# An attention block and nine experts on eight cores: relative sums spilled and returned in two transfers each, the second norm in four parcels, the first normalisation ahead of the last turned copy

## The chip, the cores and the metric

The kernel runs on one Trainium2 chip, on all 8 of its cores. Each core takes 2 of the 16 sequences; the cores exchange nothing. The metric is device time in microseconds (us) of the slowest core. The engines of a core are TensorE (PE, matrix products), VectorE (DVE), ScalarE (ACT), GpSimd (POOL) and SyncE (SP), which here only issues transfers. The transfers run on 16 DMA engines per core.

## The reference

```python
x = _layernorm(x + attention(x))          # x: 16 sequences, 256 tokens, 128 channels; 16 heads of 8
x = _layernorm(x + experts(x))

# attention
q, k, v = split(x @ Wattn + battn)
att = q k^T / sqrt(8) + einsum('bhtd,tsd->bhts', q, embk[rel])    # rel[t, s] = t - s, causal
att = softmax(where(causal, att, -inf))
y1 = einsum('bhts,bhsd->bhtd', att, v)
y2 = einsum('bhts,tsd->bhtd', att, embv[rel])                     # the relative sums
return (y1 + y2) @ Wproj + bproj

# experts: a shared one and 8 routed ones, the best 2 per token by sigmoid(x @ Wr.T + rb)
_expert = silu(x @ Wg.T) * (x @ Wu.T) @ Wd.T
```

## The kernel before

All of it is one program, written out by hand in the order of each engine; nothing is scheduled by a planner. What an engine does stands in its own block (`block.sync`, `block.gpsimd`, `block.tensor`, `block.scalar`, `block.vector`), and semaphores order them. `n` (or `m`) is the core's batch, 0 or 1.

In the attention half, PE makes scores of 16 tokens at a time (`scores`), DVE their maxima (`maxima`), ACT the exponentials (`exps`). PE turns the probabilities in groups of four blocks (`turn`, L747), and ACT or DVE copies each turned group from PSUM (`turned`, DVE L1139). `BY_DVE` says which groups DVE copies; those with slot `None` come behind the last scores. `content` (L763) makes y1 of them and `relative` (L783, L787) y2.

Both results need another layout, channels on partitions, and get it by way of DRAM, through SP's queue. y1 is spilled by `spill_y1` (L486) and returned by `back_y1` (L490); the reciprocals of the softmax sums are spilled (L494) and spread (L500). The relative sums y2 are spilled by `spill_y2` (L507), 32 partitions to a transfer, and returned by `back_y2` (L516) in pieces of 8 numbers, which `own_windows` picks. Batch 1's follow batch 0's on the same queue, each behind its waits. Two of the transfers read DRAM with these shapes, where D is 8, H 16 and T 256:

```python
# by_channel(n), read by back_y1
ap=[[T, D], [32 * T, H], [1, T]]
# spread_rden(n), destination rden[n], 128 partitions
rdend[n].unsqueeze(0).broadcast_to([D, H, T])
```

`normalise(n)` (L448, L451) adds y1 and y2 and divides by the sums, on DVE for batch 0 and on POOL for batch 1. It waits for all four returns of y2. `project_out(n)` on PE (L806) takes its result. Then DVE runs `first_norm_step`, 12 steps: the residual (L1165), statistics (L66, L70), small operations for the root (L72 to L91) and the normalised rows (L99). PE turns those rows (`turn_rows`, L813), ACT and DVE split them in two halves of 16 bits (`rows_hi`, `rows_lo`), and the experts' up-projections start.

In the expert half PE alternates `up` (L906 to L908) and `down` (L930 to L933). Per unit ACT does a silu (L1055) and a high part (L1061), DVE the product (`hidden`, L1260) and the weighted sum (`add`, L1275), POOL the low part (L621). POOL's order has `normalise(1)` behind its seventh low part. PE's order has `project_out(1)` in the expert number PROJECT_AT = 5 of batch 0 and `turn_rows(1)` in number TURN_AT = 8. The steps of the second norm lie between DVE's products and sums: `between(n, slot)` is called in three slots per expert, and from slot 17 on does two steps in each of six slots.

`invert(1)` (L1157) makes the reciprocals of batch 1's sums, which PE turns (`turn_sums`, L793) behind its contents of y1.

Of the kernel before, what the change touches and what calls it, by code (L numbers as in the profile page):

```python
# [24 lines left out]
P = 128  # L25
EPS = 1e-5
H = 16
# [75 lines left out]
def attention_and_experts(nc, x, first, Wkv, xT1, bv, Wp, bp, ekrows, evrows, Wup, Wdn, WrT, rb,  # L103
# [8 lines left out]
    B, T, C = x.shape  # L112
    D = C // H
# [24 lines left out]
    with ctx:  # L138
# [106 lines left out]
        Z2_ROW = H * 2 * 4 * 8  # L245
# [5 lines left out]
            src = y1d[n][0, 0, 0:1]  # L251
            return bass.AP(tensor=src.tensor, offset=src.offset, ap=[[T, D], [32 * T, H], [1, T]])

        def own_windows(n, a, half):

            src = y2d[n][2 * a, 4 * 8 * half:4 * 8 * half + 1]
            return bass.AP(tensor=src.tensor, offset=src.offset, ap=[[2 * 4 * 8, D * H], [D * Z2_ROW + 8, 8], [1, 8]])

        def by_window(y):

# [183 lines left out]
        def normalise(ops, eng, n):  # L444

            eng.wait_ge(y1_back[n], 32)
            eng.wait_ge(y2_back[n], 4 * 16)
            ops.tensor_tensor(turned_windows(yT2[n]), by_window(yT1[n]), turned_windows(yT2[n]),  # L448
                              ALU.add).then_inc(ysum_done[n], 1)
            eng.wait_ge(ysum_done[n], 1)  # L450
            ops.tensor_tensor(by_window(yT1[n]), turned_windows(yT2[n]), by_window(rden[n]),  # L451
                              ALU.mult).then_inc(yT_done[n], 1)
# [4 lines left out]
        def _(sp):  # L457
# [44 lines left out]
            def spill_y2(n):  # L502
                y_out_wait(sp, n, 2)
                y_out_wait(sp, n, 3)
                for quad in range(4):
                    at = slice(32 * quad, 32 * quad + 32)
                    sp.dma_start(y2d[n][quad, 0:32 * Z2_ROW].rearrange("(p f) -> p f", p=32),  # L507
                                 z2[at, :, :, :].rearrange("p h w j -> p (h w j)")).then_inc(y2_spill[n][quad // 2], 16)

            def back_y2(n):  # L510

                for a in range(2):
                    sp.wait_ge(y2_spill[n][a], 32)
                    for half in range(2):
                        at = P * a + T // 4 * half
                        sp.dma_start(yT2[n][:, at:at + T // 4].rearrange("p (w j) -> p w j", j=8),  # L516
                                     own_windows(n, a, half)).then_inc(y2_back[n], 16)

            def load_xb(n):
                sp.dma_start(xb[n][:, :, :], x[n].rearrange("(i p) c -> p i c", p=P)).then_inc(xb_in[n], 16)  # L520
# [46 lines left out]
        @block.gpsimd  # L567
        def _(pool):

            for base, width in ((0, P), (PB[G // 2], 2 * P)):  # L570
                by_group = prob[:, base:base + G // 2 * width].rearrange("p (g w) -> p g w", w=width)
                for part in range(2):
                    g = part * G // 4
                    nc.gpsimd.memset(by_group[:, g:g + G // 4, width - P + 8 * g + 16:width], 0.0).then_inc(prob_zeroed, 1)

            def residual(n):

                pool.wait_ge(xb_in[n], 16)
                nc.gpsimd.tensor_tensor(xpb[n][:, :, :], xb[n][:, :, :],
                                        bp_bc[:, :].unsqueeze(1).broadcast_to([P, 2, C]), ALU.add).then_inc(xpb_done, 1)  # L580

            def split_weights(i, hi, lo):

                pool.wait_ge(w32_in[i], 16)
                nc.gpsimd.tensor_copy(hi, w32[:, i % 2, :]).then_inc(w_hi_done, 1)
                pool.wait_ge(w_hi_done, i + 1)
                nc.gpsimd.tensor_tensor(lo, w32[:, i % 2, :], hi, ALU.subtract).then_inc(w_lo_done, 1)  # L587

            def load_weights(i, src):

                if i >= 2:
                    pool.wait_ge(w_lo_done, i - 1)
                pool.dma_start(w32[:, i % 2, :], src).then_inc(w32_in[i], 16)  # L593

            pool.wait_ge(k_spread_in, 4 * 16)
            pool.wait_ge(q2rep_in[1], 16)
            pool.wait_ge(ev_in, 16)
            for w in range(2):
                load_weights(w, Wup[:, w, :, :].rearrange("p e i -> p (e i)"))
            pool.wait_ge(bp_in, 16)  # L600
            residual(0)
            pool.wait_ge(q2_done, 2 + len(PIECES))
            split_weights(0, wuph[:, 0, :, :].rearrange("p e i -> p (e i)"),
                          wupl[:, 0, :, :].rearrange("p e i -> p (e i)"))
            pool.wait_ge(router_in, 3 * 16)
            nc.gpsimd.tensor_copy(wrh[:, :], wr32[:, :]).then_inc(wr_done, 1)
            residual(1)
            pool.wait_ge(wr_done, 1)
            nc.gpsimd.tensor_tensor(wrl[:, :], wr32[:, :], wrh[:, :], ALU.subtract).then_inc(wr_done, 1)
            split_weights(1, wuph[:, 1, :, :].rearrange("p e i -> p (e i)"),  # L610
                          wupl[:, 1, :, :].rearrange("p e i -> p (e i)"))

            pool.wait_ge(y2_back[0], 4 * 16)
            load_weights(2, Wdn.rearrange("p e a c -> p (e a c)"))
            pool.wait_ge(x1_done, 2)
            split_weights(2, wdnh[:, :, :, :].rearrange("p e a c -> p (e a c)"),
                          wdnl[:, :, :, :].rearrange("p e a c -> p (e a c)"))

            def low(n):
                pool.wait_ge(hi_done, n + 1)  # L620
                nc.gpsimd.tensor_tensor(hidl[n % KEPT][:, :], hid[n % HELD][:, :], hidh[n % KEPT][:, :],  # L621
                                        ALU.subtract).then_inc(lo_done, 1)

            for n in range(B * UNITS):
                low(n)
                if n == 2 * PROJECT_AT - 4:
                    normalise(nc.gpsimd, pool, 1)
# [329 lines left out]
        def _(act):  # L957
# [30 lines left out]
            def take_y(n, i):  # L988
                y_ready_wait(act, n, i)
                if i == 0:  # L990
                    if n:
                        act.wait_ge(y1_spill[n - 1], 16)
                    nc.scalar.activation(z1[:, 0:2, :], bank(0, n)[:, :], ACT.Copy).then_inc(y_out_a, 1)
                else:
                    if n:
                        for half in range(2):
                            act.wait_ge(y2_spill[n - 1][half], 32)
                    j0 = 4 * (i - 2)
                    nc.scalar.activation(z2[:, :, :, j0:j0 + 4].rearrange("p h w j -> p j w h"),
                                         y_bank(i, n)[:, :].rearrange("p (j w h) -> p j w h", j=4, w=8),  # L1000
                                         ACT.Copy).then_inc(y_out_a, 1)
# [78 lines left out]
        def _(dve):  # L1080
# [60 lines left out]
            def take_y(n, i):  # L1141
                y_ready_wait(dve, n, i)
                if i == 1:
                    if n:
                        dve.wait_ge(y1_spill[n - 1], 16)
                    nc.vector.tensor_copy(z1[:, 2:4, :], bank(1, n)[:, :].rearrange("p (j t) -> p j t", j=2)).then_inc(y_out_v, 1)
                else:
                    if n:
                        for half in range(2):
                            dve.wait_ge(y2_spill[n - 1][half], 32)  # L1150
                    j0 = 4 * (i - 2)
                    nc.vector.tensor_copy(z2[:, :, :, j0:j0 + 4].rearrange("p h w j -> p j w h"),
                                          y_bank(i, n)[:, :].rearrange("p (j w h) -> p j w h", j=4, w=8)).then_inc(y_out_v, 1)

            def invert(n):
                dve.wait_ge(exp_done, (n + 1) * PAIRS)
                nc.vector.reciprocal(sums[n][:, :], sums[n][:, :]).then_inc(rden_done, 1)  # L1157
# [80 lines left out]
            for o in range(2, PAIRS):  # L1238
                maxima(1, o)
                if o == 2:  # L1240
                    take_y(0, 3)
                for i in BY_DVE[1]:
                    if SLOT[1][i] == o:
                        turned(1, i)
            for i in BY_DVE[1]:
                if SLOT[1][i] is None:
                    turned(1, i)
            invert(1)
            normalise(nc.vector, dve, 0)
            for step in range(LayerNorm.STEPS + 2):  # L1250
                first_norm_step(0, step)
            take_y(1, 1)
            rows_lo(0)
            take_y(1, 3)
# [56 lines left out]
            def between(n, slot):  # L1311
# [7 lines left out]
                    rank_step(c, at - 4)  # L1319
                if c == 0:  # L1320
                    first = at - (3 * PROJECT_AT + 2)
                    if 0 <= first < 6:
                        for step in range(2 * first, min(2 * first + 2, LayerNorm.STEPS + 2)):
                            first_norm_step(1, step)
                    if at == 3 * TURN_AT:
                        rows_lo(1)
# [95 lines left out]
```

## Time and profile before

| | |
|---|---|
| runs of the kernel before | 120.89, 122.07, 125.32 us; median 122.07 |
| profiled execution | 120.84 us |
| its span on the slowest core (core 1) | 119.2 us |
| spans of the 8 cores | 114.7 to 119.2 us |
| PE / DVE / ACT / POOL busy | 85% / 70% / 56% / 43% of the span |
| chain that ended last | PE 60%, DVE 13%, issue 10%, DMA 8% |

Times in the rows are microseconds from the first instruction of the core. "SPq" is SP's own queue, and "issue" is time in which an engine waited for nothing that the profile shows. A row "A <- B" in the list of waits says that A stood idle until B had ended. In the table of stretches the DMA share is the mean busy share of the core's 16 DMA engines, and PEclk is the granted clock of PE, as a part of full speed.

### The profile page before, as it was taken

How to read it: one execution, taken by the hardware profiler on the slowest of the kernel's cores; microseconds unless marked ns; L12 is line 12 of the kernel's file. 1: busy time of each engine (PE TensorE's matmuls, PEld its weight loads, DVE VectorE, ACT ScalarE, POOL GpSimd, SP SyncE). 2: the span in 40 equal slices, each digit the busy share in tenths (PEclk: the TensorE clock that was granted, in tenths of full speed). 3: DMA queues.
4: the chain of work that ended last, by engine and by line, in shares of the span. 5: the costliest groups of instructions: out<-in, count | busy, mean ns of one | idle time of the engine just before them, and what ended most of it. 6: DMA issues, size and time to landing. Idle time of an engine off the chain costs nothing.

```text
span 119.2 us, 4253 instructions; the slowest of 8 cores (114.7 to 119.2 us)
## 1 busy us (share of the span) xinstructions
PE 100.8 (85%) x1378; PEld 81.0 (68%) x1378; DVE 83.2 (70%) x236; ACT 67.1 (56%) x236; POOL 51.4 (43%) x59
## 2 busy tenths in 40 slices
PE   5779959896969938999997999996993899999920
PEld 5575639795836616767765667895992799999810
DVE  5165498989877402469565653788699679999962
ACT  4110238798867306099896241879261785866740
POOL 7100000000006049999410069988942655774800
PEclk9999999999999999999999999999999999999999
DMA  2763544289961999271538115762000000000101
GB/s 51 168 44 44 131 114 113 54 210 220 335 175 25 263 367 319 54 225 11 36 58 343 14 59 169 205 47 15 5 0 5 5 0 0 0 5 3 49 3 44
DMA packets 17766, 11.90 MB, mean 100 GB/s; under 512 B 11216, under 2 KB 16720, under 8 KB 17104
## 3 DMA queue, kind: packets, MB, share of 16 engines
q1 hardware_dynamic: 17312, 8.08, 30.0%
q0 software_dynamic: 432, 3.54, 8.7%
q8 instruction: 12, 0.20, 0.7%
q14 instruction: 10, 0.08, 0.3%
HBM read 8.76 MB, written 2.85 MB: 97 GB/s over the span
## 4 chain that ended last, share of the span: by engine, by line
PE 60%; DVE 13%; issue 10%; DMA 8%; SPq 2%; ACT 2%; POOL 1%; DVEq 1%; ACTq 0%; POOLq 0%
PE TB L747 7%; PE S L763 4%; PE S L724 4%; DMA wkv<-in_Wkv 4%; PE S L783 3%; PE TB L783 3%; PE S L713 3%; DMA y2d<-z 2%; PE S L930 2%; PE TB L906 2%; PE S L726 2%; PE TB L908 2%; DMA yT<-y2d 2%; PE TB L907 2%; PE TB L787 2%
## 5 line engine op out<-in xcount | busy, mean ns | idle before, releaser
L978 ACT ACTIVATE prob<-S,nmax 128x256 f32<-128x256 f32 (+15 forms) x64 | 23.4, 387 | 10.4 <-DVE nmax L1131 10.1
L621 POOL TENSOR_TENSOR quads<-qbd,quads 128x256 f16<-128x256 f32 x36 | 23.8, 675 | 11.4 <-ACT quads L1061 11.1
L1131 DVE TENSOR_REDUCE nmax<-S 128x2 f32<-128x512 f32 (+15 forms) x32 | 13.7, 435 | 10.0 <-PE S L729 10.0
L1061 ACT ACTIVATE quads<-qbd 128x256 f16<-128x256 f32 x36 | 14.9, 414 | 6.2 <-DVE qbd L1260 5.7
L747 PE MATMUL TB<-ident,prob 128*128 128x128 f32 x96 | 15.2, 281 | 1.5 <-ACT prob L978 1.2
L593 POOL DMA_DIRECT2D w<-in_Wup x2 | 1.3, 628 | 32.4 <-DMA evw<-in_evrows 32.4
L978 ACT ACTIVATION_READ_ACCUMULATOR prob<-S,nmax 128x1 f32 x64 | 13.9, 218 | 0.0
L906 PE MATMUL TB<-xTh,wuph 128*128 128x256 f16 x44 | 12.0, 273 | 0.0
L908 PE MATMUL TB<-xTh,wupl 128*128 128x256 f16 x44 | 12.0, 273 | 0.0
L907 PE MATMUL TB<-xTl,wuph 128*128 128x256 f16 x44 | 12.0, 272 | 0.0
L747 PEld LDWEIGHTS TB<-ident,prob 128*128 128x128 f32 x96 | 10.1, 141 | 2.7 <-issue 2.5
L930 PE MATMUL S<-wdnh,quads 128*128 128x128 f16 x64 | 11.6, 219 | 0.2
L933 PE MATMUL S<-wdnh,quads 128*128 128x128 f16 x64 | 11.6, 219 | 0.0
L932 PE MATMUL S<-wdnl,quads 128*128 128x128 f16 x64 | 11.6, 219 | 0.0
L1055 ACT ACTIVATE qbd<-TB 128x256 f32<-128x256 f32 x22 | 8.2, 375 | 4.9 <-PE TB L908 4.4
L724 PE MATMUL S<-ekh,q 128*128 128x144 f16 (+8 forms) x64 | 10.1, 213 | 0.5 <-DVE q L1118 0.5
L1260 DVE TENSOR_TENSOR qbd<-qbd,TB 128x256 f32<-128x256 f32 x22 | 9.0, 411 | 1.7 <-ACT qbd L1055 1.4
L1275 DVE SCALAR_TENSOR_TENSOR qbd<-S,weight,qbd 128x128 f32<-128x128 f32 x32 | 9.6, 340 | 0.4 <-PE S L933 0.4
L726 PE MATMUL S<-ekl,q 128*128 128x144 f16 (+8 forms) x64 | 9.9, 211 | 0.0
L587 POOL TENSOR_TENSOR wupl<-w,wuph 128x2304 f16<-128x2304 f32 x2 | 9.3, 4631 | 0.3
L986 ACT ACTIVATE pt<-TB 128x512 f32<-128x512 f32 x13 | 7.9, 608 | 2.4 <-PE TB L747 2.4
L1139 DVE COPY pt<-TB 128x512 f32<-128x512 f32 x11 | 7.6, 689 | 1.6 <-PE TB L747 1.5
(154 smaller groups left out, 274.4 us busy)
## 6 DMA issues: line engine op xcount, KB each, us to landing
w<-in_Wup POOLq DMA_DIRECT2D x2, 1152.0 KB, 9.2
w<-in_Wdn POOLq DMA_DIRECT2D x1, 1152.0 KB, 5.5
q2rep<-qd SPq DMA_DIRECT2D x1, 1024.0 KB, 8.6
evw<-in_evrows SPq DMA_DIRECT2D x1, 1024.0 KB, 11.3
y1d<-z SPq DMA_DIRECT2D x2, 512.0 KB, 5.8
y2d<-z SPq DMA_DIRECT2D x8, 128.0 KB, 2.5
q2rep<-qd SPq DMA_DIRECT2D x1, 512.0 KB, 5.3
quads<-q_by_channel SPq DMA_DIRECT2D x4, 64.0 KB, 3.0
```

Source lines behind the costliest of these rows:

```text
L621: nc.gpsimd.tensor_tensor(hidl[n % KEPT][:, :], hid[n % HELD][:, :], hidh[n % KEPT][:, :], ALU.subtract).then_inc(lo_done, 1)
L724: nc.tensor.matmul(out_[:, s0:W2], qr, ekh[:, off + s0:off + W2], start=False, stop=False, skip_group_check=True)
L726: nc.tensor.matmul(out_[:, s0:W2], qr, ekl[:, off + s0:off + W2], start=False, stop=False, skip_group_check=True)
L747: last = nc.tensor.transpose(TB[i % 3][:, P * j:P * j + P], prob[:, at:at + P], ident[:, :])
L906: nc.tensor.matmul(b, wh, xh, start=(w == 0), stop=False, skip_group_check=True)
L907: nc.tensor.matmul(b, wh, xl, start=False, stop=False, skip_group_check=True)
L908: end = nc.tensor.matmul(b, wl, xh, start=False, stop=True, skip_group_check=True)
L930: nc.tensor.matmul(o, hh, wdnh[:, e, half, :], start=(half == 0 and i == 0), stop=False, skip_group_check=True)
L932: nc.tensor.matmul(o, hh, wdnl[:, e, half, :], start=False, stop=False, skip_group_check=True)
L978: last = nc.scalar.activation(prob[:, PB[g]:PB[g] + W2], bank(o, n)[:, 256 * a:256 * a + W2], ACT.Exp, bias=nmax[:, g:g + 1], accum_out=su ...
L1061: nc.scalar.activation(hidh[n % KEPT][:, :], hid[n % HELD][:, :], ACT.Copy).then_inc(hi_done, 1)
L1131: nc.vector.tensor_reduce(nmax[:, 2 * j:2 * j + 2], bank(o, n)[:, :].rearrange("p (a w) -> p a w", a=2)[:, :, 0:W2], AX.X, ALU.max, negate ...
```

## The change

Four things are changed. (1) The spill of the relative sums is two transfers of 64 partitions instead of four of 32; since the four blocks in DRAM lie 32 * Z2_ROW + 32 numbers apart, the destination of one transfer has the shape 2 x 32 x 1024. (2) The return is two transfers of 16 windows per partition instead of four of 8. The counts that wait for them follow. (3) DVE's `normalise(0)` stands ahead of its last turned copy, and `invert(1)` between the second and the third step of the first norm. (4) The second norm's steps come in four slots of three steps instead of six of two.

```diff
-        def own_windows(n, a, half):
+        def own_windows(n, a):
 
-            src = y2d[n][2 * a, 4 * 8 * half:4 * 8 * half + 1]
-            return bass.AP(tensor=src.tensor, offset=src.offset, ap=[[2 * 4 * 8, D * H], [D * Z2_ROW + 8, 8], [1, 8]])
+            src = y2d[n][2 * a, 0:1]
+            return bass.AP(tensor=src.tensor, offset=src.offset,
+                           ap=[[2 * 4 * 8, D * H], [4 * 8, 2], [D * Z2_ROW + 8, 8], [1, 8]])
...
-            eng.wait_ge(y2_back[n], 4 * 16)
+            eng.wait_ge(y2_back[n], 2 * 16)
...
-                for quad in range(4):
-                    at = slice(32 * quad, 32 * quad + 32)
-                    sp.dma_start(y2d[n][quad, 0:32 * Z2_ROW].rearrange("(p f) -> p f", p=32),
-                                 z2[at, :, :, :].rearrange("p h w j -> p (h w j)")).then_inc(y2_spill[n][quad // 2], 16)
+                for a in range(2):
+                    at = slice(64 * a, 64 * a + 64)
+                    sp.dma_start(y2d[n][2 * a:2 * a + 2, 0:32 * Z2_ROW].rearrange("q (p f) -> q p f", p=32),
+                                 z2[at, :, :, :].rearrange("p h w j -> p (h w j)")).then_inc(y2_spill[n][a], 16)
...
                 for a in range(2):
-                    sp.wait_ge(y2_spill[n][a], 32)
-                    for half in range(2):
-                        at = P * a + T // 4 * half
-                        sp.dma_start(yT2[n][:, at:at + T // 4].rearrange("p (w j) -> p w j", j=8),
-                                     own_windows(n, a, half)).then_inc(y2_back[n], 16)
+                    sp.wait_ge(y2_spill[n][a], 16)
+                    sp.dma_start(yT2[n][:, P * a:P * a + P].rearrange("p (s w j) -> p s w j", s=2, j=8),
+                                 own_windows(n, a)).then_inc(y2_back[n], 16)
...
-            pool.wait_ge(y2_back[0], 4 * 16)
+            pool.wait_ge(y2_back[0], 2 * 16)
...
+            normalise(nc.vector, dve, 0)
             for i in BY_DVE[1]:
                 if SLOT[1][i] is None:
                     turned(1, i)
-            invert(1)
-            normalise(nc.vector, dve, 0)
             for step in range(LayerNorm.STEPS + 2):
                 first_norm_step(0, step)
+                if step == 1:
+                    invert(1)
...
                     first = at - (3 * PROJECT_AT + 2)
-                    if 0 <= first < 6:
-                        for step in range(2 * first, min(2 * first + 2, LayerNorm.STEPS + 2)):
+                    if 0 <= first < 4:
+                        for step in range(3 * first, 3 * first + 3):
                             first_norm_step(1, step)
```

SP's queue, batch 0, before: from the spill of the reciprocals to the last return of the relative sums (z is the tile of either result, y1d and y2d are the buffers in DRAM, yT what comes back).

```order
L494 DMA rdend<-sums_turned 32x16x8 [waits sums_out]
L486 DMA y1d<-z 128x4x256 [waits y_out_by_scalar,y_out_by_vector]
L500 DMA rden<-rdend 128x1x256 [waits rden_spill0]
L490 DMA yT_0<-y1d 128x1x256 [waits y1_spill0]
L507 DMA y2d<-z 32x1024 [waits y_out_by_scalar,y_out_by_vector]
L507 DMA y2d<-z 32x1024 x3
L516 DMA yT_0<-y2d 128x8x8 [waits y2_spill0_0]
L516 DMA yT_0<-y2d 128x8x8
L516 DMA yT_0<-y2d 128x8x8 [waits y2_spill0_1]
L516 DMA yT_0<-y2d 128x8x8
```

The same place in the changed kernel.

```order
L495 DMA rdend<-sums_turned 32x16x8 [waits sums_out]
L487 DMA y1d<-z 128x4x256 [waits y_out_by_scalar,y_out_by_vector]
L501 DMA rden<-rdend 128x1x256 [waits rden_spill0]
L491 DMA yT_0<-y1d 128x1x256 [waits y1_spill0]
L508 DMA y2d<-z 2x32x1024 [waits y_out_by_scalar,y_out_by_vector]
L508 DMA y2d<-z 2x32x1024
L515 DMA yT_0<-y2d 128x16x8 [waits y2_spill0_0]
L515 DMA yT_0<-y2d 128x16x8 [waits y2_spill0_1]
```

The spills are two instead of four and have three dimensions; each return waits for one of them. Batch 1 reads alike.

DVE, the end of the attention half, before: the last maxima, the last turned copy, the sums' inversion, the two operations of `normalise(0)` and the first steps of the norm.

```order
L1131 TENSOR_REDUCE nmax<-S 128x2 x2
L1139 COPY pt<-TB 128x512
L1157 RECIPROCAL sums<-sums 128x32
L448 TENSOR_TENSOR yT_0<-yT_0 128x256
L451 TENSOR_TENSOR yT_0<-yT_0,rden 128x2x16x8
L1165 TENSOR_TENSOR xpb<-XB,xpb 128x256
L66 BN_STATS ln_stats<-xpb 128x6 x2
L70 BN_AGGR ln_mean_var<-ln_stats 128x2 x2
```

The same place in the changed kernel, whose line numbers there are one lower or higher.

```order
L1130 TENSOR_REDUCE nmax<-S 128x2 x2
L449 TENSOR_TENSOR yT_0<-yT_0 128x256
L452 TENSOR_TENSOR yT_0<-yT_0,rden 128x2x16x8
L1138 COPY pt<-TB 128x512
L1164 TENSOR_TENSOR xpb<-XB,xpb 128x256
L66 BN_STATS ln_stats<-xpb 128x6 x2
L1156 RECIPROCAL sums<-sums 128x32
L70 BN_AGGR ln_mean_var<-ln_stats 128x2 x2
```

The normalisation stands ahead of the copy, and the inversion among the norm's steps.

DVE, the expert half of batch 0: the second norm's steps (L66 to L99) between products (L1260) and sums (L1275), as a piece of the difference.

```order
+L70 BN_AGGR ln_mean_var<-ln_stats 128x2 x2
 L1260 TENSOR_TENSOR qbd<-qbd,TB 128x256
-L70 BN_AGGR ln_mean_var<-ln_stats 128x2 x2
 L72 TENSOR_SCALAR ln_work<-ln_mean_var 128x2
-L1275 SCALAR_TENSOR_TENSOR qbd<-S,weight,qbd 128x128 x2
 L74 TENSOR_SCALAR ln_work<-ln_work 128x2
 L77 TENSOR_TENSOR ln_work<-ln_work 128x2
-L1260 TENSOR_TENSOR qbd<-qbd,S 128x256
+L1275 SCALAR_TENSOR_TENSOR qbd<-S,weight,qbd 128x128 x2
 L79 TENSOR_TENSOR ln_work<-ln_work 128x2
 L81 SCALAR_TENSOR_TENSOR ln_work<-ln_work 128x2
+L85 SCALAR_TENSOR_TENSOR ln_work<-ln_work 128x2 x2
```

The steps come closer together, and behind the last of them (L99) now stand a product and a pair of sums that stood ahead of it.

## Rows read from the trace of the kernel before

**Rows 1.** The page: PE's busy time, share and instructions; one transfer, us to landing.
```profile
PE 100.8 (85%) x1378; PEld 81.0 (68%) x1378; DVE 83.2 (70%) x236; ACT 67.1 (56%) x236; POOL 51.4 (43%) x59
...
w<-in_Wdn POOLq DMA_DIRECT2D x1, 1152.0 KB, 5.5
```

**Rows 2.** The list of waits: us in total, times, longest.
```profile
PE XB L813 <- DVE qbd L99: 1.7, 1, 1.7
...
PE XB L806 <- POOL yT L451: 1.0, 1, 1.0
...
PE XB L806 <- DVE yT L451: 0.7, 1, 0.7
```

**Rows 3.** The chain that ended last, in order of time: start, us, what.
```profile
64.73 1.86 PE S L763 x32
...
74.50 0.37 SPq L507
...
79.27 2.41 DMA yT<-y2d
...
83.54 0.68 PE XB L806 x4
...
91.88 0.42 PE XB L813 x2
...
93.55 0.27 PE S L906
113.17 0.16 PE S L930
```

**Rows 4.** Stretches: busy time of each engine, PEclk, DMA share, GB/s.
```profile
47.80:49.30 1.50, 1.50 (x43) 1.10 (x32) 0.16 (x1) 0.06 (x1) 1.50 (x1) 1.00 0.05 16
49.40:50.40 1.00, 1.00 (x19) 0.67 (x17) 1.00 (x2) 0.00 (x0) 1.00 (x2) 1.00 0.50 122
...
76.00:77.60 1.60, 1.60 (x17) 1.44 (x15) 1.30 (x4) 1.23 (x6) 1.60 (x3) 1.00 0.93 275
78.70:81.20 2.50, 2.50 (x33) 2.32 (x32) 1.95 (x6) 1.96 (x7) 2.15 (x4) 1.00 0.89 51
```

**Rows 5.** The stretch 49.4 to 50.4 in 40 slices: DMA share in tenths, GB/s.
```profile
DMA  1359998198000000022333545555455545464552
GB/s 41 123 205 164 82 123 82 41 41 41 0 0 0 0 0 0 0 82 82 123 123 123 205 164 205 205 205 205 164 205 205 205 164 205 164 246 164 205 205 82
```

**Rows 6.** SP in order of time, batch 0: start, us, line, transfer.
```profile
47.77 0.70 SPq L500 DMA_DIRECT2D rden<-rdend  x1
48.93 0.60 SPq L490 DMA_DIRECT2D yT<-y1d  x1
50.32 1.73 SPq L507 DMA_DIRECT2D y2d<-z  x4
```

**Rows 7.** POOL, DVE and PE in order of time around the first normalisation.
```profile
60.44 0.57 POOL L593 DMA_DIRECT2D w<-in_Wdn  x1 [2.36 <-DMA yT<-y2d]
60.65 0.66 DVE L1131 TENSOR_REDUCE nmax<-S 128x2 f32<-128x192 f32 x2
62.14 0.69 DVE L1139 COPY pt<-TB 128x512 f32<-128x512 f32 x1 [0.84 <-PE TB L747]
...
63.01 0.36 DVE L448 TENSOR_TENSOR yT<-yT 128x256 f32<-128x256 f32 x1
...
63.47 0.42 DVE L451 TENSOR_TENSOR yT<-yT,rden 128x256 f32<-128x256 f32 x1
...
64.04 0.68 PE L806 MATMUL XB<-wp,yT 128*128 128x128 f32 x4 [0.70 <-DVE yT L451]
```

**Rows 8.** DVE in order of time, the second norm's last steps.
```profile
88.56 0.42 DVE L1260 TENSOR_TENSOR qbd<-qbd,S 128x256 f32<-128x256 f32 x1
...
90.36 0.59 DVE L1275 SCALAR_TENSOR_TENSOR qbd<-S,weight,qbd 128x128 f32<-128x128 f32 x2
```

**Rows 9.** Stretches of core 2 (first) and core 6, as in rows 4.
```profile
92.00:94.00 2.00, 2.00 (x19) 1.54 (x18) 1.02 (x3) 0.76 (x3) 0.30 (x2) 0.60 0.00 0
...
44.00:46.00 2.00, 1.91 (x30) 1.33 (x33) 0.38 (x1) 1.09 (x1) 2.00 (x1) 0.50 1.00 338
```

More of the change, by code:

```diff
@@ L996, in take_y @@
                         for half in range(2):
-                            act.wait_ge(y2_spill[n - 1][half], 32)
+                            act.wait_ge(y2_spill[n - 1][half], 16)
                     j0 = 4 * (i - 2)
@@ L1149, in take_y @@
                         for half in range(2):
-                            dve.wait_ge(y2_spill[n - 1][half], 32)
+                            dve.wait_ge(y2_spill[n - 1][half], 16)
                     j0 = 4 * (i - 2)
```

## The prediction

> **What bounds the kernel now.** I read the page's busy shares first, then the list of waits, then the chain that ended last, then the queue of SyncE (SP) beside the DMA share. TensorE (PE) is busy for 85% of the 119.2 us [rows 1], so time is won or lost only where PE itself stands. It stands at three places that this change touches: 0.7 us for the first batch's normalisation (DVE, L451), 1.0 us for the second batch's (POOL, L451), and 1.7 us for the last step of the second norm (DVE, L99) [rows 2]. The chain shows why the last two matter. From 74.50 us it runs through SP's issue of the relative sums' spill, the return, POOL, the projection at 83.54, the norm's steps and the turn at 91.88 to the up-projection at 93.55, and from there it stays on PE up to the down-projection at 113.17 [rows 3]. A microsecond between 74.50 and 93.55 is a microsecond at the end, unless PE has other work for it. The profiled execution took 120.84 us for its span of 119.2. My sum is made against 120.84; the median of the runs, 122.07, lies 1.2 us higher.
>
> **The spill.** Before, each spill is four transfers of 128 KB that name 32 rows outermost on both sides. Now it is two of 256 KB, and their side in DRAM is named as 2 x 32 x 1024: outermost size 2, where the tile's side has 64 partitions. The trace shows what a small outermost size does. The spread of the reciprocal sums (L500) and the return of y1 (L490) read DRAM with an outermost size of 8, into 128 partitions. The queue then runs at a DMA share of 0.50, which is 8 of the 16 engines, while the four-transfer spill, 32 rows outermost, runs at 0.93 and 275 GB/s [rows 4]. I read from it that the smaller outermost size limits how many engines a transfer gets, and take 2 engines for each new spill.
>
> The Trainium skill states this rule ("DMA: Bandwidth & Descriptors", section "Why a DMA increments its semaphore by 16 and not by 1"): the engines used are the largest number up to 16 that divides the sizes of both sides' slowest dimensions, and SP's queue takes the lowest-numbered ones. By that rule both spills sit on the same 2 engines; without it, on 16, and the sum would be that of rival 2. The share of 0.50 agrees.
>
> Price: in the slices of full flow the 8 engines move 205 GB/s [rows 5], 25.6 GB/s each. In the spill of before an engine moves 275/(0.93 x 16) = 18.5 GB/s [rows 4], but there 16 share the way to memory. Two engines are nearer to the 8-engine case, so I take 25.6 and keep 18.5 as the bad end. Both transfers are 524,288 bytes: 524/51.2 = 10.2 us (14.2 at 18.5). Start-up: L500 is issued at 47.77 and its data flows from about 49.4 [rows 4, 6], so 1.5 us. For the landing I add 0.3, an estimate. The second spill has landed 12.0 us after the first one's issue.
>
> **The return.** The same 4096 pieces of 32 bytes, in two transfers for four. Their outermost sizes are 256 windows and 128 partitions, so all engines work. The second half has to wait for the second spill and decides: 1.5 start-up, 65.5 KB at 51 GB/s [rows 4] 1.3, landing 0.3. From the first spill's issue to the last window this makes 12.0 + 3.1 = 15.1 us. Before it was 74.50 to 79.27 + 2.41 = 81.68 [rows 3], 7.2 us. The windows come **7.9 us later** in each batch. The issues saved, about 0.4 us each [rows 3], lie on SP inside this time; nothing is queued behind them there that could use it, as the next batch's transfers wait for data that comes much later.
>
> **First batch, with the normalisation moved.** The spill is issued at 50.32 [rows 6]. Before, the last window is seen at 60.44, and POOL had waited 2.36 us for it [rows 7]; now it comes at 50.32 + 15.1 = 65.4. The normalisation now stands ahead of the last turned copy, right behind the maxima that end at 60.65 + 0.66 = 61.3. With the windows there it would take away up to the 0.7 us of [rows 2]. Now DVE stands from 61.3 to 65.4, and behind it the last turned copy (0.69), which PE's last contents of y1 need, and the projection's norm. From L448's start to L451's end it is 63.47 + 0.42 - 63.01 = 0.88, and PE starts 0.15 later [rows 7]. The projection starts at 65.4 + 0.1 + 0.88 + 0.15 = 66.5 instead of 64.04: **+2.5**. The copy lies beside the projection, whose own length is about the same, so the contents behind shift by 2.5 too. The inversion of the sums, put between two norm steps, costs nothing while PE does 1.86 us of contents [rows 3] before it asks for them; without that cover, its own 0.3 us. POOL's load of the down weights waits for the same windows and starts 5 us later; it lands in 5.5 us [rows 1], by 71, and POOL takes it up only after the norm, at about 69.6 + 2.5: hidden.
>
> **Second batch.** Its spill is issued at 74.50 + 2.5 = 77.0 and the windows land at 92.1. POOL's two operations with their gaps took 83.54 - 81.68 = 1.86 [rows 3]. The projection starts at 93.95 instead of 83.54: **+10.4** in all. PE stands there for over 8 us. POOL's low parts are queued behind its wait, and so are DVE's products once their five buffers are full; they resume together, as before.
>
> **The norm in four parcels.** The same 14 small operations in four slots of the loop instead of six. Ahead of L99 stand one hidden product (0.42) and one pair of additions (0.59) fewer [rows 8]. That is worth 1.0 of the 1.7 us of PE's wait at the turn. The ends are 0 (the chain of small dependent steps is what is slow) and 1.7 (the whole wait). I take **-1.0**.
>
> **The clock.** Behind longer stands of PE its granted clock has fallen: 0.60 on core 2 behind the waits for projection and turn, 0.50 on core 6 behind the standstill around 43 us [rows 9], the lower of its levels 1.2 and 2.4 GHz. Two slices like core 2's lose about 1.7 us of PE's work. Behind the 8 us I expect it on every core, with 0.7 us of it hidden in what is left of the turn's wait: +1.0. Behind the first stand (3 us) about every second core: +0.8. Together **+1.8**, ends 0 and 3.4.
>
> **Sum:** 120.84 + 10.4 - 1.0 + 1.8 = 132.0 us, 9% slower.
>
> **Rivals.**
> 1. *Two engines, and slow ones.* At 18.5 GB/s each [rows 4] a pair of spills takes 4.0 us longer. First batch +6.5, second another 11.9: 120.84 + 18.4 - 1.0 + 1.8 = 140.0. For it: no row shows 2 engines alone. Against it: the 18.5 were measured with 16 at work.
> 2. *All 16 engines take the spill: not slower.* It would be so if the wide side, 64 partitions, decided. The place is the share behind L507: above 0.8 it goes this way. Then the early normalisation gives 0.5 of its 0.7, the saved issues and longer start-ups of the transfers come to some -0.3, the parcels to -1.0: 120.84 - 1.8 = 119.0, at the best 118. Against it: L490 and L500 are 128 partitions wide on the tile's side and get 8 engines all the same.
> 3. *Two engines each, but different ones.* The spills then run side by side in 5.1 us, and the windows come 2.8 us later (7.9 less 5.1). The first batch hides that (50.32 + 10.0 = 60.3, ahead of 61.3): 120.84 - 0.5 + 2.8 - 1.0 + 0.5 for the clock = 122.6. For it: 2 of 16 leave room. Against it: at 49.4 to 50.4, with L490 issued and L500 running, the share stays at 0.50 [rows 4].
>
> **How the numbers follow.** Two engines, the same ones: 0.73, 132.0, with an own range of 127 to 136.5 (25.6 down to 22 GB/s, the clock from 0 to 3.4, the parcels from 0 to 1.7). Slow engines: 0.09, 140. All 16: 0.12, 119. Separate pairs: 0.06, 122.6. The first case alone does not hold 8 in 10, so the range takes in the second: 126.5 to 140. About 2% is what a measurement of this kernel can tell from no change. Slower by over 2%: 0.73 + 0.09 + a third of the separate pairs = 0.84. Faster: a quarter of the all-16 case = 0.03. Within 2%: 0.13.
>
> **What would show it.** Right: a DMA share near 0.13 for 10 us behind each y2 spill; the last window some 15 us behind the first spill's issue; DVE waiting at its normalisation from 61 to 65 and PE behind it; PE waiting for POOL's second operation for over 8 us; a granted clock near 0.5 behind that; a wait at the turn below 1.7 us. Wrong: a share above 0.8 (the engine step fails, the time is near 119); 5 us of flow instead of 10 (the same-pair step); a wait at the turn as before (the parcels).

## The result, and the profile after

The changed kernel takes 140.68 us (median of 4 runs, 140.12 to 142.84), the kernel before 121.97 us beside it. The ratio is 1.157, with a 95% interval of 1.140 to 1.174: 15.7% slower, where 9% were forecast. The profiled execution is the one of 142.84 us, 1.2 to 1.9% above the other three, so the stages below are also read as means over its 8 cores.

The page of the changed kernel, to be read beside [rows 1]: the shares, the chain, and the group of the projection with its idle time.

```profile
span 141.2 us, 4245 instructions; the slowest of 8 cores (133.0 to 141.2 us)
PE 104.0 (74%) x1378; PEld 83.0 (59%) x1378; DVE 82.7 (59%) x236; ACT 66.8 (47%) x236; POOL 51.5 (36%) x59
PEclk9999999999997579999655999999555999999997
PE 43%; DMA 29%; DVE 11%; issue 10%; ACT 2%; SPq 1%; POOL 1%; DVEq 1%; ACTq 0%; POOLq 0%
DMA y2d<-z 20%; DMA yT<-y2d 5%; PE S L762 4%; DMA wkv<-in_Wkv 3%; PE TB L782 3%; PE S L782 3%; PE TB L746 2%; PE S L929 2%; PE TB L905 2%; PE TB L907 2%; PE TB L906 2%; PE S L932 2%; PE S L931 2%; PE XB L805 2%; PE TB L786 2%
```

PE's own work has hardly grown (100.8 to 104.0 us), and its share fell from 85% to 74%. The spill of the relative sums alone is 20% of the chain that ended last. The clock, at 9 in every slice of the page before, has dips. The chain itself, to be read beside [rows 3]:

```profile
51.73 0.53 SPq L508
52.30 14.63 DMA y2d<-z
66.99 4.75 DMA yT<-y2d
71.83 0.44 DVE yT L449
...
72.93 1.20 PE XB L805 x4
74.13 3.57 PE S L762 x32
...
85.74 0.54 SPq L508
86.33 13.85 DMA y2d<-z
100.24 2.99 DMA yT<-y2d
...
105.09 1.19 PE XB L805 x4
```

It now passes through both batches' spills. In the first batch the windows come 20.0 us behind the issue (51.73 to 71.74), in the second 17.5 (85.74 to 103.23). The waits, to be read beside [rows 2]:

```profile
PE XB L805 <- POOL yT L452: 11.3, 1, 11.3
...
POOL yT L449 <- DMA yT<-y2d: 10.5, 1, 10.5
...
DVE yT L449 <- DMA yT<-y2d: 9.1, 1, 9.1
PE XB L805 <- DVE yT L452: 8.1, 1, 8.1
```

PE stands 8.1 us at the first projection and 11.3 at the second, before 0.7 and 1.0. The wait at the turn (L812) is no longer in this core's list, and on one other core it is 0.3 us. The stretches of core 0, in the columns of [rows 4]:

```profile
74.00:78.00 4.00, 4.00 (x38) 1.53 (x40) 2.63 (x16) 0.60 (x1) 0.00 (x0) 0.50 0.69 276
86.90:94.00 7.10, 6.85 (x75) 6.03 (x72) 5.70 (x16) 5.67 (x20) 4.47 (x7) 1.00 0.13 39
93.00:96.00 3.00, 0.75 (x8) 0.42 (x5) 1.98 (x7) 1.65 (x6) 0.00 (x0) 1.00 0.13 52
105.00:109.00 4.00, 3.90 (x24) 3.44 (x25) 1.91 (x7) 0.69 (x2) 2.90 (x5) 0.50 0.00 0
```

The two spills of batch 1 run one behind the other at a DMA share of 0.13, which is 2 of 16 engines, for more than 12 us in all. They move 39 GB/s, later 52. PE's clock is 0.50 behind both stands.

The table shows where the time went: for each core the differences between the starts of the first spill's issue, the first projection, the second batch's spill, POOL's addition, the second projection and its turn, and the end; averaged over the 8 cores of each profiled execution. The columns on the right belong to experiments told below.

| us, mean of 8 cores | before | changed | four spills | batch 0 on two | batch 1 on two |
|---|---|---|---|---|---|
| start to spill, batch 0 | 47.8 | 48.7 | 47.9 | 49.4 | 49.4 |
| to projection 0 | 13.6 | 19.8 | 13.0 | 19.6 | 12.4 |
| to spill, batch 1 | 10.5 | 12.7 | 11.0 | 12.5 | 10.9 |
| to POOL's addition | 7.7 | 17.5 | 7.6 | 7.4 | 17.5 |
| to projection 1 | 1.7 | 1.7 | 1.7 | 1.7 | 1.7 |
| to the turn of batch 1 | 8.3 | 8.4 | 7.0 | 7.0 | 8.8 |
| to the end | 27.7 | 27.8 | 27.9 | 27.9 | 27.5 |
| span | 117.3 | 136.8 | 116.0 | 125.5 | 128.2 |

The run with the two spills alone, told below, has 19.2, 12.6 and 17.1 us in the stages to projection 0, to the spill of batch 1 and to POOL's addition, so the changed column is not peculiar to its execution.

### The profile page after: what moved, and what is told of

The parts are those of the page before. It is cut to its first block, busy times and chain, and to the rows that moved or that the text cites. A ratio compares the mean times of both kernels' runs of the same rounds, so it can differ in the third digit from the quotient of the medians.

```text
span 141.2 us, 4245 instructions; the slowest of 8 cores (133.0 to 141.2 us)
## 1 busy us (share of the span) xinstructions
PE 104.0 (74%) x1378; PEld 83.0 (59%) x1378; DVE 82.7 (59%) x236; ACT 66.8 (47%) x236; POOL 51.5 (36%) x59
## 4 chain that ended last, share of the span: by engine, by line
PE 43%; DMA 29%; DVE 11%; issue 10%; ACT 2%; SPq 1%; POOL 1%; DVEq 1%; ACTq 0%; POOLq 0%
DMA y2d<-z 20%; DMA yT<-y2d 5%; PE S L762 4%; DMA wkv<-in_Wkv 3%; PE TB L782 3%; PE S L782 3%; PE TB L746 2%; PE S L929 2%; PE TB L905 2%; PE TB L907 2%; PE TB L906 2%; PE S L932 2%; PE S L931 2%; PE XB L805 2%; PE TB L786 2%
## 5 line engine op out<-in xcount | busy, mean ns | idle before, releaser
L977 ACT ACTIVATE prob<-S,nmax 128x256 f32<-128x256 f32 (+15 forms) x64 | 23.4, 382 | 10.4 <-DVE nmax L1130 10.2
L1130 DVE TENSOR_REDUCE nmax<-S 128x2 f32<-128x512 f32 (+15 forms) x32 | 13.6, 434 | 12.7 <-PE S L728 12.7
L805 PE MATMUL XB<-wp,yT 128*128 128x128 f32 x8 | 2.4, 454 | 19.5 <-POOL yT L452 11.3
L1054 ACT ACTIVATE qbd<-TB 128x256 f32<-128x256 f32 x22 | 8.2, 374 | 16.2 <-PE TB L907 15.7
L977 ACT ACTIVATION_READ_ACCUMULATOR prob<-S,nmax 128x1 f32 x64 | 13.6, 213 | 0.0
L805 PEld LDWEIGHTS XB<-wp,yT 128*128 128x128 f32 x8 | 1.9, 322 | 19.9 <-issue 19.9
L929 PE MATMUL S<-wdnh,quads 128*128 128x128 f16 x64 | 12.1, 225 | 0.8 <-ACT quads L1060 0.7
L932 PE MATMUL S<-wdnh,quads 128*128 128x128 f16 x64 | 12.1, 225 | 0.0
L931 PE MATMUL S<-wdnl,quads 128*128 128x128 f16 x64 | 12.1, 225 | 0.0
L746 PEld LDWEIGHTS TB<-ident,prob 128*128 128x128 f32 x96 | 10.1, 141 | 2.4 <-issue 2.3
L723 PE MATMUL S<-ekh,q 128*128 128x144 f16 (+8 forms) x64 | 10.4, 217 | 0.5 <-DVE q L1117 0.5
L1260 DVE TENSOR_TENSOR qbd<-qbd,TB 128x256 f32<-128x256 f32 x22 | 9.1, 412 | 2.4 <-ACT qbd L1054 2.2
L725 PE MATMUL S<-ekl,q 128*128 128x144 f16 (+8 forms) x64 | 10.2, 215 | 0.0
L1275 DVE SCALAR_TENSOR_TENSOR qbd<-S,weight,qbd 128x128 f32<-128x128 f32 x32 | 9.6, 341 | 0.5 <-PE S L932 0.5
```

Source lines behind the costliest of these rows:

```text
L723: nc.tensor.matmul(out_[:, s0:W2], qr, ekh[:, off + s0:off + W2], start=False, stop=False, skip_group_check=True)
L746: last = nc.tensor.transpose(TB[i % 3][:, P * j:P * j + P], prob[:, at:at + P], ident[:, :])
L929: nc.tensor.matmul(o, hh, wdnh[:, e, half, :], start=(half == 0 and i == 0), stop=False, skip_group_check=True)
L931: nc.tensor.matmul(o, hh, wdnl[:, e, half, :], start=False, stop=False, skip_group_check=True)
L932: end = nc.tensor.matmul(o, hl, wdnh[:, e, half, :], start=False, stop=(half == 1), skip_group_check=True)
L977: last = nc.scalar.activation(prob[:, PB[g]:PB[g] + W2], bank(o, n)[:, 256 * a:256 * a + W2], ACT.Exp, bias=nmax[:, g:g + 1], accum_out=su ...
```

## The experiments

The theory (A) is the prediction's: the outermost size of 2 leaves each spill on 2 engines, and that alone costs the time. The rivals are that the early normalisation makes DVE wait ahead of a copy (B), that the returns in two are dearer (C), and that the size of the transfers matters and not their shape. The cuts of the edits leave out the counts of waits that follow from them.

**The spill back in four transfers, all else changed.**

```diff
-                for a in range(2):
-                    at = slice(64 * a, 64 * a + 64)
-                    sp.dma_start(y2d[n][2 * a:2 * a + 2, 0:32 * Z2_ROW].rearrange("q (p f) -> q p f", p=32),
+                for quad in range(4):
+                    at = slice(32 * quad, 32 * quad + 32)
+                    sp.dma_start(y2d[n][quad, 0:32 * Z2_ROW].rearrange("(p f) -> p f", p=32),
```

> The changed kernel with the spill of the relative sums back in four transfers of 32 rows; the two returns, the early normalisation and the four parcels stay. Theory A, the outermost size of 2 leaves each new spill on 2 DMA engines and all of the loss comes from it: 119 to 121 us, a ratio to the kernel before of 0.98 to 0.995, and a DMA share above 0.8 behind the spill. Theory B, the early normalisation makes DVE wait ahead of its last turned copy and this costs much by itself: above 125 us. Theory C, the returns in two transfers start later or issue longer: some 2 us above A.

Measured: 118.91 us beside 121.41, ratio 0.983 (0.975 to 0.991). All of the loss is gone with this one edit, and the rest of the change is a gain. The time lies just below theory A's 119 to 121 us, the ratio inside its range, and the second batch's spill runs at a DMA share of 0.84 and 231 GB/s.

**The spill in two transfers, all else as before** (the same lines the other way).

> The kernel before with only its spill changed, to two transfers of 2 x 32 rows. Theory A: 139 to 142 us, ratio 1.14 to 1.17, as in the changed kernel, since the spill alone carries the loss. Theory B or C: clearly less than that, below 135 us.

Measured: 140.63 us, ratio 1.160 (1.148 to 1.173), the changed kernel's time. B and C are out as causes of the loss.

**The shape, not the size: the padding left out, two spills of 64 rows.** The reads of `own_windows` lose the same padding, 8 numbers of their stride.

```diff
-        Y2_BLOCK = 32 * Z2_ROW + 4 * 8
+        Y2_BLOCK = 32 * Z2_ROW
...
-                    sp.dma_start(y2d[n][2 * a:2 * a + 2, 0:32 * Z2_ROW].rearrange("q (p f) -> q p f", p=32),
+                    sp.dma_start(y2d[n][2 * a:2 * a + 2, :].rearrange("q f -> (q f)")[0:64 * Z2_ROW].rearrange("(p f) -> p f", p=64),
```

> The changed kernel with two spills of 64 rows as before, but with the padding between the blocks in DRAM left out, so that the side in DRAM is 64 x 1024 and its outermost size 64. The returns have the same shapes and read other numbers, so y2 is not the reference's. Theory A: 16 engines, a share above 0.8 and 118.5 to 120.5 us. If the size of a transfer (256 KB) or its 64 rows were the trouble, it would stay near 140 us.

Measured: 119.80 us, ratio 0.986 (0.975 to 0.996). The same 256 KB from the same 64 partitions, in as many transfers, but with 64 outermost. In the stretch of batch 1's spills (core 3, columns as above):

```profile
74.70:77.00 2.30, 2.30 (x23) 2.05 (x22) 1.88 (x5) 1.89 (x9) 2.30 (x4) 1.00 0.81 232
```

A share of 0.81 against 0.13, and 232 GB/s against 39. The outermost size in DRAM decides, though the tile's side is 64 wide both times.

**One spill of 128 rows, 4 x 32 x 1024 in DRAM.**

```diff
-                for a in range(2):
-                    at = slice(64 * a, 64 * a + 64)
-                    sp.dma_start(y2d[n][2 * a:2 * a + 2, 0:32 * Z2_ROW].rearrange("q (p f) -> q p f", p=32),
-                                 z2[at, :, :, :].rearrange("p h w j -> p (h w j)")).then_inc(y2_spill[n][a], 16)
+                sp.dma_start(y2d[n][0:4, 0:32 * Z2_ROW].rearrange("q (p f) -> q p f", p=32),
+                             z2[:, :, :, :].rearrange("p h w j -> p (h w j)")).then_inc(y2_spill[n][0], 16)
```

> The changed kernel with one spill of all 128 rows, whose side in DRAM is 4 x 32 x 1024. Theory A gives it 4 engines, a DMA share near 0.25 and half of the flow's 12.9 us: the second batch's windows come 11 us behind the issue instead of 17.5, the first batch's 12 behind it, and the whole takes 123 to 127 us. If the number of rows or of transfers counted and not the outermost size, it would be no faster than two transfers on the chip, 138 us or more, or else near 120.

Measured: 135.21 us, ratio 1.116 (1.104 to 1.127). The order is as forecast, between 2 engines and 16, but the time is 8 us above my expectation. Here and in the next run both returns wait for the whole spill, so the rows of the flow say more than the time.

**One spill of 128 rows, 8 x 16 x 1024 in DRAM** (the same edit with 8 blocks of 16 rows; one run).

> The changed kernel with one spill of 128 rows, in DRAM 8 x 16 x 1024; the returns have the same shapes and read other numbers, so y2 is not the reference's. By the outermost size it gets 8 engines and a share near 0.5. The flow took 12.7 us on 2 engines and 8.6 on 4. If a slow start of some 4 to 5 us, at half an engine's pace, is what keeps 4 from 5 us, then 8 engines, with 16 rows each, all of them in the slow start, need 5 us, and the time is 126 to 130 us. If the pace per engine were the same from the start, 3 us and 122.

Measured: 127.35 us in the one run, inside the 126 to 130 of the slow start. But the kernel before had a median of 124.08 beside it, 2.7 us above the 121.41 of the first experiments, so the time can't decide against the 122 of a steady pace; the flow does, with 4.5 us where the slow start asked for 5 and the steady pace for 3. The flow of the second batch's spill, outermost 4 (core 1) and outermost 8 (core 7):

```profile
81.50:90.10 8.60, 6.50 (x72) 5.71 (x69) 6.64 (x19) 6.14 (x21) 4.12 (x7) 1.00 0.22 62
```

```profile
76.90:81.30 4.40, 4.40 (x49) 4.01 (x47) 3.71 (x11) 3.45 (x12) 4.05 (x7) 1.00 0.42 116
```

| outermost size in DRAM | DMA share | GB/s | 524 KB take | time, us |
|---|---|---|---|---|
| 2 | 0.13 | 41 | 12.7 | 140.7 |
| 4 | 0.22 | 62 | 8.5 | 135.2 |
| 8 | 0.42 | 116 | 4.5 | 127.4 |
| 64 | 0.81 | 232 | 2.3 | 119.8 |

(The 41 GB/s of the first line are 524 KB over 12.7 us, the mean over the cores from the first to the last 4 KB piece.) The share follows the outermost size; the pace does not double from 2 to 4. The trace's DMA packets show a slow start in every one of these flows: the mean time of a 4 KB piece on its engine, lowest and highest of the 8 cores, in batch 1.

| outermost size | first 2 us | 2 to 4 us | 4 to 6 us | later |
|---|---|---|---|---|
| 2 | 256 to 273 ns | 210 to 239 | 171 to 183 | 164 to 166 |
| 4 | 260 to 269 | 336 to 341 | 207 to 209 | 159 |
| 8 | 322 to 364 | 186 to 193 | 159 | |
| 64 | 235 to 261 | about 160 | | |

Most later pieces take 159 ns, and at the start they mix with pieces of 290 ns and more. With 16 engines nearly the whole flow lies in the start. On 4 engines the slowness is also uneven: the last 1.7 us on core 1 run at a share of 0.12, with two of the four engines done. The next run asks whose start it is.

**The halves swapped: upper 64 rows first** (both loops run over `(1, 0)`; one run).

> The changed kernel with the upper 64 rows spilled and returned first. The first 4 to 5 us of flow were slow, 300 ns a row instead of 159. Theory A, it is a matter of the start, whichever rows go first: the same again, and the first half flows for 7.6 us, the second for 5.3. Theory B, it belongs to rows 0 to 63: the first half (now the upper rows) flows at 159 ns at once. The time stays near 140.7 us in both.

Measured: 141.45 us, and the first 3.6 us of flow in batch 1 on core 6:

```profile
85.40:89.00 3.60, 3.60 (x38) 3.24 (x37) 3.09 (x8) 2.86 (x11) 2.83 (x5) 1.00 0.10 26
```

The same stretch of the changed kernel, and the 4 us behind it, on core 1:

```profile
80.70:84.50 3.80, 3.80 (x42) 3.45 (x41) 3.29 (x8) 2.86 (x11) 2.96 (x5) 1.00 0.11 29
84.50:88.50 4.00, 2.96 (x36) 2.49 (x33) 3.19 (x12) 3.51 (x11) 1.42 (x3) 1.00 0.13 49
```

26 GB/s in the one and 29 in the other, with other rows first, and 49 later. Taken from the first piece on and on the same core 6, both kernels move 28 GB/s for 3.6 us and then 44, and in both the first half of the rows takes 7.3 us and the second 5.6. So the slow part belongs to the start and not to the rows: theory A. What makes it slow was not found.

**Each batch alone on two engines** (the shape `2 x 32` for `n == 0`, or for `n == 1`, four transfers for the other).

> The changed kernel, but only batch 0's relative sums are spilled as 2 x 32 rows; batch 1's in four transfers of 32 rows. From the table of stretches: the first projection 6 to 7 us later, 2 us more for half the clock behind PE's stand, nothing in the second batch: 118.9 + 8.5 = 127 to 128 us, ratio 1.045 to 1.06. If the cover in the first batch were as long as predicted (2.5 us lost), 122 us.

> The changed kernel, but only batch 1's relative sums are spilled as 2 x 32 rows. Windows 10 us later at the second projection, and a stretch of half clock behind it of 1 to 1.5 us: 118.9 + 11.3 = 129 to 131 us, ratio 1.065 to 1.08. If the two batches' losses are independent, this and the run with batch 0 alone add up to the changed kernel's loss over the run with four spills (21.8 us), else there is an overlap.

Measured: 130.12 us, ratio 1.056 (1.048 to 1.065), for batch 0, and 132.40 us beside the same 124.08 for batch 1, a ratio of the medians of 1.067. Both times lie above the expected ones, both ratios inside. The kernel before was slower on this chip than on the first, so I read the table of stages. Against the run with four spills, batch 0 alone adds 6.6 + 1.5 = 8.1 us in its two stages, batch 1 alone 9.9 + 1.8 = 11.7, together 19.8. The changed kernel adds 6.8 + 1.7 + 9.9 + 1.4 = 19.8. By the stages the two losses are independent and add up.

**The early normalisation alone**, with the inversion among the norm's steps.

```diff
+            normalise(nc.vector, dve, 0)
             for i in BY_DVE[1]:
                 if SLOT[1][i] is None:
                     turned(1, i)
-            invert(1)
-            normalise(nc.vector, dve, 0)
```

> The kernel before with the first normalisation ahead of the last turned copy and the inversion among the norm's steps; transfers and parcels as before. Theory A, from the run with four spills: the 0.7 us that PE waited for DVE becomes a wait of 0.5 us for ACT's copy of the last turned group, so 0.1 to 0.2 us are gained, 121.2 us, ratio 0.995 to 1.0. Theory B, of the prediction: 0.5 us or more, and PE waits for nothing there.

Measured: 121.18 us beside 121.75, ratio 0.996 (0.991 to 1.000): a gain of 0 to 1 us, which can't tell theory A's 0.1 to 0.2 from theory B's 0.5. The stages can. On seven of the eight cores before, the projection starts 13.7 us behind the spill, and on all cores of this run 12.9 to 13.3. The contents behind it then wait 0.5 us for ACT's copy of the last turned group, and the next stage is 0.5 us longer (10.9 to 11.1, before 10.4 to 10.6). About 0.4 us are left, more than A and close to B's size, though PE does wait, as A said. In PE's timeline of the run with four spills, where it shows alike:

```profile
63.11 0.65 PE L805 MATMUL XB<-wp,yT 128*128 128x128 f32 x4
64.22 1.93 PE L762 MATMUL S<-pt,v 128*32 128x256 f32 x32 [0.46 <-ACT pt L985]
```

**The four parcels alone** (`0 <= first < 4` and three steps each).

> The kernel before with the second norm's steps in four slots of three; all else as before. Theory A, from the run with four spills: PE's wait at the turn goes from 1.7 us to 0.3, and the time by 1.2 to 1.4 us, 120.1 us, ratio 0.988 to 0.992. Theory B: the sums and products that now stand behind the norm are missed later and half of it is given back, 120.8.

Measured: 120.14 us beside 121.75, ratio 0.979 (0.972 to 0.986), while the medians of all runs stand at 0.987. The wait at the turn falls from 1.7 to 0.3 us, as theory A said, and the stage from the projection to the turn is 7.0 us instead of 8.3 on every core. But theory B is there too. The product and the sums that now stand behind the norm come later, and so does ACT's high part, which waits for the product. Behind the turn PE waits 0.85 us for it, before 0.1. PE in order of time, core 1:

```profile
90.91 0.41 PE L813 MATMUL XB<-ident,qbd 128*128 128x128 f32 x2 [0.34 <-DVE qbd L99]
...
92.17 0.22 PE L930 MATMUL S<-wdnh,quads 128*128 128x128 f16 x1 [0.85 <-ACT quads L1061]
```

The stage behind the turn is 27.8 to 28.0 us on every core, before 27.3 to 27.4 on six of the eight. So 0.5 of the 1.4 us are given back, and 0.9 remain. The other two cores before, 2 and 3, had 28.9 and 28.6, with core 2's clock at 0.60 in it [rows 9]. No core of the four runs with parcels and a spill on 16 engines is so long, so the shorter wait at the turn seems to spare the clock as well; no run tests that alone.

**The returns in two transfers alone.**

> The kernel before with the relative sums returned in two transfers instead of four, spills as before. Theory A: the flow of 4096 pieces of 32 bytes sets the return's length, so nothing changes, 121.2 to 121.6 us, ratio 0.997 to 1.003. Theory B: the saved issues bring the windows 0.5 us earlier, 120.9 us. Theory C: the start-up is longer by 0.5 us, 121.9 us.

Measured: 122.49 us, ratio 1.007 (1.003 to 1.011). The loss of 0.7 us is nearest to theory C's 0.5, but the stages don't place it in the return. The stage up to POOL's addition is 7.7 us here against 7.7 before, since the second return is issued 0.8 us earlier and its last piece comes 0.8 us later behind that issue; the run with four spills has 7.6 against the 7.3 of the run with order and parcels, which differs only in the returns. Where the rest of the loss lies stays open.

**Early normalisation and parcels, all transfers as before.**

> The kernel before with early normalisation and four parcels; all transfers as before. If the parts add up: 119.9 us, ratio 0.985 to 0.990, within 0.3 us of the run with four spills and two returns (0.983). If that one is faster by more than 0.5 us, the two returns have a gain of their own.

Measured: 120.08 us, ratio 0.984 (0.978 to 0.989), as expected. With the parcels alone (0.979) and the four spills (0.983) it forms one group; the intervals overlap, and I can't say which of the three is best. All three beat both kernels of the case, and what they have in common is the parcels.

## Why the prediction was right and wrong

- **The mechanism** held. The spill got 2 engines, both spills the same ones (they flowed one after the other at 0.13 and never at 0.25), and this is the whole loss. The shares 0.13, 0.22, 0.42 and 0.81 for outermost sizes 2, 4, 8 and 64 bear out the prediction's reading. The rule of the Trainium skill that the prediction names ("DMA: Bandwidth & Descriptors", section "Why a DMA increments its semaphore by 16 and not by 1") agrees with them. Rivals 2 and 3 are out; of rival 1, see next. One reading was better than its ground: the 0.50 of [rows 4] is a mean over slices of up to 9 tenths, a gap and slices of 4 to 6 tenths, and only the last, at 205 GB/s [rows 5], show 8 engines at work.
- **The price of the flow** was the first term mis-sized, and it enters twice: 10.2 us forecast, 12.7 measured. The 25.6 GB/s per engine of [rows 5] are right for the later part (52 GB/s on two). The first 3.6 us run at little more than half of it. The same rows had it in sight: the slices of 8 and 9 tenths at their start move 41 to 164 GB/s, those of 4 to 6 tenths behind the gap mostly 164 to 205. Rival 1 had 14.2 us from the 18.5 GB/s of the spill before, and the prediction held against it that 16 engines share the way to memory there. The packets show another reading: 18.5 GB/s are 221 ns a piece, and two engines alone take 256 to 273 ns a piece in their first 2 us, so a pace as slow as this needs no 16 engines at work. The windows of batch 1 came 17.5 us behind the issue instead of 15.1, and the stage grew by 9.8 us where 7.9 were forecast.
- **The first batch** was mis-sized most: +2.5 us forecast, +6.2 measured. On five of the eight cores the windows land 17.5 to 18.2 us behind the issue instead of 15.1, mostly by the flow, and the stage is 18.7 to 19.4 us, 5.0 to 5.6 above the usual 13.7. On cores 0, 2 and 4 the second return also takes 3.9 to 4.4 us from its issue to the last piece, elsewhere 2.6 to 2.8, and the stage is 20.8 to 21.2. Why it is longer there is open. That this return can be long was in sight: before, the windows of batch 0 came 60.44 - 50.32 = 10.1 us behind the issue [rows 6, 7], in batch 1 7.2. The prediction took the 10.1 for what was and batch 1's return for what would be, so that the first batch got 5.0 us of delay and not the 7.9 that it claims for each.
- **The clock**: behind the first stand I gave every second core a dip (+0.8). PE stood 5.6 us and more there, and on every core the clock behind it is 0.50 to 0.52. The projection takes 1.20 us instead of 0.68 and the contents 3.57 instead of 1.86 (the chains after and before [rows 3]): +2.2. The second dip (+1.0, with part hidden) is 1.4, the difference between 8.4 and 7.0 us in the table.
- **The parcels** were taken at -1.0, and 0.9 is what they give alone: 1.4 up to the turn, less 0.5 behind it. The size was right by luck. The prediction counted what stood ahead of L99, which would have cut the wait by 1.0 us; it was cut by 1.4, and the price behind the turn was put at nothing.
- **The cover** of inversion and copy held: nothing in the list of waits names them. The early normalisation, with the windows there, gives some 0.4 us, near the 0.5 of rival 2: it takes away the wait of 0.7, and ACT's copy, next in line, gives 0.5 of 0.9 back.
- **The return** of batch 1 was sized rightly: from the spill's landing (86.33 + 13.85) to the last window (103.23) it took 3.05 us, 3.1 forecast. That two returns cost 0.7 us against four, by the run with them alone, was put at nothing.

Sum of stages behind the first spill: 6.2 + 2.2 + 9.8 + 0.1 + 0.1 = 18.4, and the medians differ by 18.7. The forecast had 2.5 + 0.8 + 7.9 + 0.0 = 11.2. Of the 7.2 us between them, 3.7 are the first batch, 1.4 the first dip of the clock and 1.9 the second batch. The time, 140.68, lies 0.7 us above the range's upper end, which was rival 1's 140.0: the range took each term's error by itself, while the flow, the first batch's return and the clock all erred to one side, and the slow flow entered with the same short return and the same clock.

## What to carry to other kernels

Before two transfers are merged into one, look at the outermost size that the merged shape gets on each side: if a padding turns 64 rows into 2 x 32, a transfer that ran on 16 engines runs on 2, and saving two issues of 0.4 us cost 8 to 10 us a batch here. A price per engine read from the middle of a long flow is too good for a short one: here the first 2 us took 256 to 273 ns a piece, the rest soon 159. When a delay is laid on a transfer chain that occurs twice, price each occurrence by its own rows of before, and add to every long stand of TensorE the half clock behind it. A gain that comes from removing one wait is bounded by the next one in line: here the early normalisation kept about half of what it won at the projection, and the parcels 0.9 of 1.4 us.

## What the runs showed of the hardware that was not expected

A spill starts slowly: 26 to 29 GB/s in the first 4 us on two engines and 52 later, whichever rows go first, and on 16 engines the start is nearly all there is (235 to 261 ns a piece in 2.3 us). On four engines 128 rows of 4 KB took 8.5 us, on eight 4.5. And two returns of twice the size were no cheaper than four: ratio 1.007 (1.003 to 1.011).
